# A two-layer cross-attention kernel on one core: GpSimd issues the five transfers of the inputs' statistics and transposed layouts, and normalises x and context apart

## The chip, the cores and the metric

The kernel runs on one core of one Trainium2 chip. The metric is the device time of one execution in microseconds (us), lower is better; given is the median of several runs. Engines are named as the profile names them: PE (TensorE), DVE (VectorE), ACT (ScalarE), POOL (GpSimd) and SP (SyncE, which here only issues DMA transfers). SPq and POOLq stand for transfers that these two issue.

## What is computed

64 independent sequences of 128 tokens by 256 features (`x`), each with a context of the same shape and one conditioning vector, in float32. Three attention layers of 16 heads (16 wide) and one MLP follow each other; between the layers stand layer norms:

```
xq  = (1+scale_q[n])  * layernorm(x[n])   + shift_q[n]      # layer 0: both inputs are normalised
xkv = (1+scale_kv[n]) * layernorm(ctx[n]) + shift_kv[n]
x   = x + attention(xq @ Wq, xkv @ Wk, xkv @ Wv) @ Wp
xm  = layernorm(x) * (1+sc_sa[n]) + sh_sa[n]
x   = x + g_sa[n] * self_attention(xm)                      # layer 1
x   = x + attention(layernorm(x), ctx[n])                   # layer 2: the raw context
xm  = layernorm(x) * (1+sc_ff[n]) + sh_ff[n]
x   = x + g_ff[n] * (gelu(xm @ fc1) @ fc2)
```

The change concerns `layernorm(x[n])` and `layernorm(ctx[n])` of layer 0 for the sequences from n = 2 on.

## The kernel before

All sequences run through one software pipeline of 207 slots, written out as a loop over slots on every engine. A new sequence enters every three slots, and layer l of sequence n is five slots behind layer l-1, so that in the middle of the run each slot holds one task of each kind, of different sequences and layers. Every engine works through its own list of a slot in the order in which it is written; semaphores carry the dependences. Slots are named below by their remainder by three: in a slot of **kind 1** PE also computes the whole first MLP product (`fc1`), in kind 2 and kind 0 half of the second one (`fc2`) each. A slot is counted from its first `scores` matmul on PE (L921, `ps_x<-kp,qp`).

What each slot does around the change, in the order of its list:

- PE: `scores` (waits until the padded copies `qp` and `kp` of the slot before have landed), the projections of q and k (L936), the output projection (L957), v (L950), the transposed scores (L969), MLP parts (L1013, L1023), the transposes of the normalised rows `hn` (L986), and the product with the probabilities (L997).
- ACT copies q and k out of PSUM (L637). SP then issues four transfers that pad them, `pad_q` (L386, L387) and `pad_k` (L393, L394); the `scores` of the next slot need all four. After them SP stores the row maxima (L405), waits until these have landed and spreads them (L410, `pad_max`), and writes the ones (L398, `pad_ones`, written at the head of the next slot).
- POOL moves the attention's output (L567, L568, two transfers), computes `rstd` (L539, which DVE's `hn`, L797, waits for) and a residual with its bias (L546).

The inputs of sequence n are prepared ahead of slot 3n. DVE takes mean and variance of the rows in token layout (`input_stats`), POOL computes the reciprocal deviation (L520, L526), and DVE turns the small table by 32x32 blocks (`turn_stats`, L746). The table is then stored to DRAM (L428, 16 KB) and, once it has landed, spread to all partitions by two transfers with a broadcast source (L433, 128 KB each); x and the context come a second time, in a transposed layout, through two loads (L421, L416, 128 KB each). POOL normalises both (four operations, `normalize_inputs`, L555 and L559) and ACT scales them into `xT` and `cT` (L594).

All five of these transfers are issued by SP, in its list between other transfers: the store and the spread at the end of a slot of kind 1 (`spread_stats`, at slot 3n-2) ahead of the store of a finished output (L445), with SP's wait for the landing of the first between them; the two loads (`load_transposed`) at the head of a slot of kind 2, ahead of that slot's `pad_q`. `normalize_inputs` runs at the end of POOL's list in the slot of kind 2 (3n-1), once rows and transposed inputs have landed.

Of the kernel before, what the change touches and what calls it, by code (L numbers as in the profile page):

```python
# [25 lines left out]
ALU = mybir.AluOpType  # L26
AX = mybir.AxisListType

P = 128
D = 256  # L30
KT = D // P
# [11 lines left out]
BY_TOKEN = 2  # L43
SPLIT = B - 3
RAW = 6
# [27 lines left out]
def single(p, slot):  # L73
    n, off = divmod(slot - p, STEP)
    return n if off == 0 and 0 <= n < B else None


def task_i(slot):
    return single(0, slot)
# [18 lines left out]
def task_a(slot):  # L98
    return layered(5, slot)
# [28 lines left out]
def inputs_ahead(slots, slot):  # L128

    n = single(-slots, slot)  # L130
    return n if n is not None and n >= BY_TOKEN else None
# [11 lines left out]
def build(nc, a, out):  # L143
    with ExitStack() as ctx:
# [5 lines left out]
        def sem(name):  # L150
            return ctx.enter_context(nc.semaphore(name))
# [35 lines left out]
        xrT = ring(2, "xrT", [P, KT, P])  # L187
        crT = ring(RAW, "crT", [P, KT, P])
# [7 lines left out]
        in_stT = sb("in_stT", [P, 32])  # L196
        in_rows = ring(2, "in_rows", [P, 4, P])
        in_ve = sb("in_ve", [P, 2])
        in_hn = sb("in_hn", [P, 2, D])
        in_hnT = in_hn[:, :, :].rearrange("p j (t q) -> p j t q", t=KT)  # L200
# [59 lines left out]
        in_h_ready = sem("in_h_ready")  # L260
        in_st_turned = sem("in_st_turned")
        in_st_stored = sem("in_st_stored")
        in_centred = sem("in_centred")
        xb0_ready = sem("xb0_ready")
        t0_done = sem("t0_done")
        t0_copied = sem("t0_copied")
# [20 lines left out]
        v_done = sems("v_done", 3)  # L287
# [57 lines left out]
        def after(eng, sem_, x):  # L345
            if x > 0:
                eng.wait_ge(sem_, x)
# [9 lines left out]
        def _(sp):  # L357
# [52 lines left out]
                sp.dma_start(qp[l][HD:P:32, :, :].bitcast(F32),  # L410
                             max_dram[slot % 2].rearrange("(c g) q -> g c q", g=G)[:, 0:C4]).then_inc(m_padded[l], 16)

            def load_context(n):

                after(sp, v_done[2], n - RAW + 1)
                sp.dma_start(crT[n % RAW][:, :, :], a["ctx_T"][n].rearrange("(t p) q -> p t q", p=P))\  # L416
                    .then_inc(crT_loaded[n % RAW], 16)

            def load_transposed(n):
                sp.wait_ge(in_h_ready, n - 1)  # L420
                sp.dma_start(xrT[n % 2][:, :, :], a["x_T"][n].rearrange("(t p) q -> p t q", p=P)).then_inc(xrT_loaded[n % 2], 16)  # L421
                load_context(n)

            def spread_stats(n):

                sp.wait_ge(in_st_turned, n - BY_TOKEN + 1)
                after(sp, in_rows_loaded[n % 2], 32 * (n // 2 - 1))
                sp.dma_start(in_dram[n % 2].rearrange("j (k i) -> k j i", k=4), in_stT[:, :]).then_inc(in_st_stored, 16)  # L428
                sp.wait_ge(in_st_stored, 16 * (n - BY_TOKEN + 1))
                sp.wait_ge(in_h_ready, n - 1)  # L430
                for r, j in ((0, 0), (2, 4)):
                    step = 2 - r // 2
                    sp.dma_start(in_rows[n % 2][:, r:r + 2, :],  # L433
                                 in_dram[n % 2][j:j + step + 1:step, :].unsqueeze(0).to_broadcast([P, 2, P]))\
                        .then_inc(in_rows_loaded[n % 2], 16)

            def load_gate(n):
                after(sp, y_gated, n - 4)
                after(sp, xb_ready[2], n - 4)
# [7 lines left out]
            for slot in range(SLOTS):  # L447
                if task_b(slot - 1):
                    pad_ones(*task_b(slot - 1))
                if slot == 3:  # L450
                    store_gates()
                if single(8, slot) is not None and single(8, slot) < BY_TOKEN:
                    load_context(single(8, slot))
                if inputs_ahead(4, slot) is not None:
                    load_transposed(inputs_ahead(4, slot))
                n = single(1, slot)
                if n is not None and n + 2 < B:
                    sp.wait_ge(in_h_ready if n < BY_TOKEN else in_stat_done, n + 1)
                    sp.wait_ge(xb0_ready, n + 1)
                    load_inputs(n + 2)  # L460
                if task_b(slot) and slot != B1:
                    pad_q(slot, *task_b(slot))
                    pad_k(slot, *task_b(slot))
                if task_c(slot):
                    store_max(slot, *task_c(slot))
                    pad_max(slot, *task_c(slot))
                if slot == 2:
                    pad_q(B1, *task_b(B1))
                    pad_k(B1, *task_b(B1))
                if single(4, slot) is not None:  # L470
                    load_gate(single(4, slot))
                if inputs_ahead(2, slot) is not None:
                    spread_stats(inputs_ahead(2, slot))
                if task_y(slot) is not None:
                    store(task_y(slot))
            for j in range(2):
# [3 lines left out]
        def _(pool):  # L480
# [48 lines left out]
            def input_base(n):  # L529
                pool.wait_ge(xc_loaded[n % 2], 32 * (n // 2 + 1))  # L530
                after(pool, y_ready, n - 6)
                nc.gpsimd.tensor_tensor(xb[n % 7][:, :], x_in[n % 2][:, :], rows[:, RP0, :], ALU.add)\
                    .then_inc(xb0_ready, 1)

            def norm_step(slot, n, l):
                s = slot % 2
                pool.wait_ge(ve_ready[l], n + 1)
                after_task(pool, h_ready, task_a(slot - 2))
                nc.gpsimd.tensor_tensor(rstd[s][:, :], ve[s][:, :], eps_pow[:, 2, 0:1], ALU.pow)\  # L539
                    .then_inc(rstd_ready[l], 1)  # L540
                if l == 0:
                    pool.wait_ge(gate_loaded[n % 5], 16 * (n // 5 + 1))
                pool.wait_ge(x_ready[l], n + 1)
                pool.wait_ge(h_ready[l], n + 1)
                bias = (gate[n % 5][:, 1, :], rows[:, RCA, :], gate[n % 5][:, 3, :])[l]
                nc.gpsimd.tensor_tensor(xb[n % 7][:, :], xres[s][:, :], bias, ALU.add).then_inc(xb_ready[l], 1)  # L546

            def normalize_inputs(n):
                means, rstds = in_rows[n % 2][:, 0:2, :], in_rows[n % 2][:, 2:4, :]
                pool.wait_ge(in_rows_loaded[n % 2], 32 * (n // 2))  # L550
                pool.wait_ge(xrT_loaded[n % 2], 16 * (n // 2))
                pool.wait_ge(crT_loaded[n % RAW], 16 * (n // RAW + 1))
                pool.wait_ge(t0_copied, n)
                for j, raw in enumerate((xrT[n % 2], crT[n % RAW])):
                    nc.gpsimd.tensor_tensor(in_hnT[:, j, :, :], raw[:, :, :], means[:, j:j + 1, :].to_broadcast([P, KT, P]),  # L555
                                            ALU.subtract).then_inc(in_centred, 1)
                for j in range(2):
                    pool.wait_ge(in_centred, 2 * (n - BY_TOKEN) + j + 1)
                    last_op = nc.gpsimd.tensor_tensor(in_hnT[:, j, :, :], in_hnT[:, j, :, :],  # L559
                                                      rstds[:, j:j + 1, :].to_broadcast([P, KT, P]), ALU.mult)  # L560
                last_op.then_inc(in_h_ready, 1)

            def move_attention(slot, n, l):

# [7 lines left out]
            for slot in range(SLOTS):  # L572
                if task_n(slot):
                    move_attention(slot - 1, *task_n(slot))
                if task_i(slot) is not None:
                    input_base(task_i(slot))
                if task_a(slot):
                    norm_step(slot, *task_a(slot))
                if slot in (1, 2):
                    input_rstd(slot)  # L580
                if inputs_ahead(5, slot) is not None and slot > 1:
                    input_rstd(inputs_ahead(5, slot))
                if inputs_ahead(1, slot) is not None:
                    normalize_inputs(inputs_ahead(1, slot))
                load_weights(slot)

        @block.scalar
        def _(act):
# [11 lines left out]
            def inputs_copy(slot, n):  # L600
                if n == 0:
                    act.wait_ge(modtab_ready, NSS)
                if n < BY_TOKEN:
                    act.wait_ge(t0_done, n + 1)
                    x_and_c = Y0[:, :].rearrange("p (j t q) -> p j t q", j=2, t=KT)
                else:
                    act.wait_ge(in_h_ready, n + 1)
                    x_and_c = in_hnT
                xt_free(slot)
                for t in range(KT):  # L610
                    modulate(xT[slot % 2], x_and_c[:, 0, t, :], n, M_SCQ, M_BQ, t)
                for t in range(KT):
                    last_op = modulate(cT, x_and_c[:, 1, t, :], n, M_SCKV, M_BKV, t)
                last_op.then_inc(t0_copied, 1)
# [507 lines left out]
```

## Time and profile before

| | |
|---|---|
| median of 3 runs | 2054.16 us (2041.5 to 2066.74) |
| the profiled execution | 2040.48 us, of which 2038.7 us is the span from the first to the last instruction |
| mean granted TensorE clock | 0.949 of full speed |
| busy, share of the span | PE 92%, DVE 71%, ACT 62%, POOL 37% |
| DMA queues | SP's 198.3 MB, POOL's 29.7 MB |

The busy shares are averages over a start of 198 us with half-filled slots, a long regular stretch and a tail. Transfers count as no engine's busy time: SP's queue is read from the timeline and from the waits, not from this table.

### The profile page before, as it was taken

The numbers are of one execution on the slowest core, as the hardware profiler recorded it, in microseconds if no ns is written. First come the engines' busy times: TensorE is split into PE (matmuls) and PEld (weight loads), VectorE is DVE, ScalarE is ACT, GpSimd is POOL, SyncE is SP. The second block draws the span as 40 slices with busy tenths as digits, with TensorE's granted clock in tenths as the row PEclk, the third lists the DMA queues.
The fourth block names the chain that finished last, engine by engine and source line by source line (L and its number), as shares of the span: only waits on it lengthen the run. The fifth ranks groups of instructions, "written<-read, shape, count | busy, mean of one in ns | idle before, by whom it ended". The sixth has DMA issues, their size and how long they took to land.

```text
span 2038.7 us, 63331 instructions
## 1 busy us (share of the span) xinstructions
PE 1882.2 (92%) x24530; PEld 1667.5 (82%) x24530; DVE 1445.7 (71%) x2522; ACT 1273.4 (62%) x2687; POOL 764.1 (37%) x1237
## 2 busy tenths in 40 slices
PE   5689999999999999999999999999999999999986
PEld 5568888888888888888888888888888888888876
DVE  3467677677777777767867767777777778777752
ACT  1337566567666666656766666666666677666653
POOL 2333343344344344334334333344434434343320
PEclk8679899899999999989999999999999999999988
DMA  6333333344334334333333333333433433333310
GB/s 214 110 118 118 101 121 116 106 126 129 111 108 126 103 120 125 118 98 123 119 114 119 121 103 114 108 120 119 124 101 117 126 120 121 115 121 108 97 49 27
DMA packets 256417, 231.97 MB, mean 114 GB/s; under 512 B 62136, under 2 KB 238968, under 8 KB 255992
## 3 DMA queue, kind: packets, MB, share of 16 engines
q1 hardware_dynamic: 242504, 198.26, 32.0%
q0 software_dynamic: 13616, 29.65, 4.1%
q8 instruction: 199, 3.26, 0.7%
q14 instruction: 98, 0.80, 0.1%
HBM read 93.87 MB, written 12.81 MB: 52 GB/s over the span
## 4 chain that ended last, share of the span: by engine, by line
PE 72%; DMA 11%; SPq 8%; issue 5%; DVE 2%; ACT 1%; POOL 0%; ACTq 0%; DVEq 0%
PE ps_y L936 19%; PE ps_y L1023 9%; PE ps_y L1013 9%; PE ps_x L969 8%; PE ps_y L997 7%; PE ps_y L957 7%; PE ps_y L950 6%; PE ps_x L921 5%; DMA qp<-q 5%; DMA in_scratch<-in_stT 3%; DMA max_scratch<-nmT 2%; SPq L386 2%; PE ps_y L986 2%; SPq L393 1%; SPq L433 1%
## 5 line engine op out<-in xcount | busy, mean ns | idle before, releaser
L760 DVE TENSOR_REDUCE nm<-ps_x 128x16 f32<-128x2048 f32 x192 | 440.3, 2293 | 249.2 <-PE ps_x L921 249.2
L645 ACT ACTIVATE prob<-ps_x 128x1024 f32<-128x1024 f32 x384 | 372.3, 1022 | 275.9 <-PE ps_x L969 275.9
L637 ACT ACTIVATE q<-ps_y,cols 128x128 f32<-128x128 f32 x384 | 120.2, 364 | 368.0 <-PE ps_y L936 368.0
L752 DVE RECIPROCAL rsum<-o_sum 128x256 f32<-128x256 f32 x192 | 333.3, 1736 | 20.8 <-DMA o_sum<-att 20.5
L567 POOL DMA_DIRECT2D o_sum<-att x192 | 112.3, 585 | 563.5 <-ACT o_sum L655 552.7
L539 POOL TENSOR_TENSOR rstd<-ve,eps_pow 128x1 f32<-128x1 f32 x192 | 108.0, 563 | 522.1 <-DVE ve L791 522.1
L1023 PE MATMUL ps_y<-w_fc,hT 128*128 128x128 f32 x2048 | 271.4, 281 | 3.4 <-DVE v L809 2.0
L1013 PE MATMUL ps_y<-mlpT,w_fc 128*128 128x128 f32 x2048 | 262.7, 283 | 0.9 <-ACT mlpT L594 0.9
L1023 PEld LDWEIGHTS ps_y<-w_fc,hT 128*128 128x128 f32 x2048 | 242.8, 191 | 19.2 <-issue 3.0
L1013 PEld LDWEIGHTS ps_y<-mlpT,w_fc 128*128 128x128 f32 x2048 | 245.2, 196 | 9.1 <-ACT mlpT L594 1.3
L936 PE MATMUL ps_y<-xT,w_q 128*128 128x128 f32 x1536 | 245.5, 308 | 4.2 <-ACT cT L594 3.2
L969 PEld LDWEIGHTS ps_x<-qp,kp 17*128 17x128 f32 x6144 | 191.3, 188 | 69.0 <-issue 69.0
L969 PE MATMUL ps_x<-qp,kp 17*128 17x128 f32 x6144 | 228.2, 285 | 4.2 <-DVE nm L760 3.3
L921 PE MATMUL ps_x<-kp,qp 16*128 16x128 f32 x3072 | 133.8, 291 | 102.3 <-issue 59.3
L921 PEld LDWEIGHTS ps_x<-kp,qp 16*128 16x128 f32 x3072 | 108.0, 193 | 143.7 <-issue 102.5
L957 PE MATMUL ps_y<-w_o,oT 128*128 128x256 f32 x768 | 215.2, 406 | 8.8 <-DVE oT L755 8.4
L936 PEld LDWEIGHTS ps_y<-xT,w_q 128*128 128x128 f32 x1536 | 205.9, 208 | 19.8 <-issue 4.9
L997 PE MATMUL ps_y<-prob,v 128*32 128x128 f32 x6144 | 210.2, 277 | 5.6 <-ACT prob L645 5.5
L997 PEld LDWEIGHTS ps_y<-prob,v 128*32 128x32 f32 x6144 | 156.2, 110 | 34.3 <-issue 16.0
L957 PEld LDWEIGHTS ps_y<-w_o,oT 128*128 128x128 f32 x768 | 143.3, 208 | 22.6 <-DVE oT L755 9.7
L663 ACT ACTIVATE hT<-ps_y,cols 128x128 f32<-128x128 f32 x512 | 139.8, 382 | 9.1 <-PE ps_y L1013 8.4
L654 ACT COPY att<-ps_y 128x512 f32<-128x512 f32 x192 | 115.1, 600 | 38.0 <-PE ps_y L997 37.9
(93 smaller groups left out, 2851.1 us busy)
## 6 DMA issues: line engine op xcount, KB each, us to landing
gate<-gates_scratch SPq DMA_DIRECT2D x64, 512.0 KB, 3.7
qp<-q SPq DMA_DIRECT2D x192, 128.0 KB, 2.1
kp<-k SPq DMA_DIRECT2D x192, 128.0 KB, 2.2
o_sum<-att POOLq DMA_DIRECT2D x384, 64.0 KB, 1.9
qp<-q SPq DMA_DIRECT2D x192, 112.0 KB, 2.2
kp<-k SPq DMA_DIRECT2D x192, 112.0 KB, 2.3
in_rows<-in_scratch SPq DMA_DIRECT2D x124, 128.0 KB, 3.1
x_in<-in_x SPq DMA_DIRECT2D x64, 128.0 KB, 2.1
```

Source lines behind the costliest of these rows:

```text
L645: nc.scalar.activation(prob[:, :, 2 * e:2 * e + 2, :], x_of[:, :, 2 * e:2 * e + 2, :], ACT.Exp, scale=SCALE).then_inc(done[l], 1)
L663: last_op = nc.scalar.activation(hT[:, m, :], src[:, j * P:(j + 1) * P], ACT.Gelu_apprx_tanh, bias=cols[:, FC1B + m:FC1B + m + 1])
L752: nc.vector.reciprocal(flat(rsum[:, :, :]), o_and_sum[:, 1, :]).then_inc(sum_inverted[l], 1)
L760: nc.vector.tensor_reduce(nm[slot % 2][:, 0:H].rearrange("p (c g) -> p g c", g=G), x_of, AX.X, ALU.max, negate=True).then_inc(max_done[l], 1)
L921: last_op = nc.tensor.matmul(x_of[:, g, c, :], qp[l][r, c, :], kp[l][r, c, :], start=True, stop=True)
L936: last_op = nc.tensor.matmul(Y0[:, c0 + m * P:c0 + (m + 1) * P], w[:, t, m * P:(m + 1) * P], tile[:, t, :], start=t == 0, stop=t == KT - 1)
L950: last_op = nc.tensor.matmul(Y2[:, 0:D], src[:, t, :], w_v[l][:, t, :], start=t == 0, stop=t == KT - 1)
L957: last_op = nc.tensor.matmul(Y3[:, 0:D], oT[(slot - 1) % 2][:, t, :], w_o[l][:, t, :], start=t == 0, stop=t == KT - 1)
L969: last_op = nc.tensor.matmul(x_of[:, g, c, :], kp[l][r, c, :].bitcast(F32), qp[l][r, c, :].bitcast(F32), start=True, stop=True)
L997: last_op = nc.tensor.matmul(Y1[32 * g:32 * g + 32, c0:c0 + P], flat(v[l][:, 8 * t + 2 * g + e, :, :]), prob[:, g, 2 * e + t, :], start=Tr ...
L1013: last_op = nc.tensor.matmul(dst[:, j * P:(j + 1) * P], w_fc1[:, t, m * P:(m + 1) * P], mlpT[:, t, :], start=t == 0, stop=t == KT - 1)
L1023: last_op = nc.tensor.matmul(Y2[:, D + c0:D + c0 + P], hT[:, m, :], w_fc2[:, m, c0:c0 + P], start=m == 0, stop=m == MT - 1)
```

## The change

SP no longer issues any of the five transfers. On POOL, for sequence n:

- slot 3n-4 (kind 2), last in the list: `store_stats`, the 16 KB store, which waits for DVE's `turn_stats` of the same slot;
- slot 3n-3 (kind 0): `spread_stats`, the two 128 KB spreads, between the input's bias addition (`input_base`) and `rstd`; it begins with the wait for the store's landing. After `rstd` and the residual: `load_transposed`, the two 128 KB loads;
- slot 3n-2 (kind 1), last: `normalize_input(n, 0)`, the two operations on x;
- slot 3n-1 (kind 2), ahead of the next `store_stats`: `normalize_input(n, 1)`, the two operations on the context.

The sizes and sources of the transfers stay. ACT gets one more semaphore to wait for ahead of its scaling (x and context are counted apart). The core of the diff:

```
             for slot in range(SLOTS):                                  # sync
...
-                if single(8, slot) is not None and single(8, slot) < BY_TOKEN:
-                    load_context(single(8, slot))
-                if inputs_ahead(4, slot) is not None:
-                    load_transposed(inputs_ahead(4, slot))
...
-                if inputs_ahead(2, slot) is not None:
-                    spread_stats(inputs_ahead(2, slot))
...
+            def store_stats(n):                                        # gpsimd
+                pool.wait_ge(in_st_turned, n - BY_TOKEN + 1)
+                after(pool, in_rows_loaded[n % 2], 32 * (n // 2 - 1))
+                nc.gpsimd.dma_start(in_dram[n % 2].rearrange("j (k i) -> k j i", k=4), in_stT[:, :]).then_inc(in_st_stored, 16)
+            def spread_stats(n):
+                pool.wait_ge(in_st_stored, 16 * (n - BY_TOKEN + 1))
+                after(pool, in_h_ready, n - 1)
+                for r, j, step in ((0, 0, 2), (2, 4, 1)):
+                    nc.gpsimd.dma_start(in_rows[n % 2][:, r:r + 2, :],
+                                        in_dram[n % 2][j:j + step + 1:step, :].unsqueeze(0).to_broadcast([P, 2, P]))\
+                        .then_inc(in_rows_loaded[n % 2], 16)
...
                 if task_i(slot) is not None:
                     input_base(task_i(slot))
+                if inputs_ahead(3, slot) is not None:
+                    spread_stats(inputs_ahead(3, slot))
                 if task_a(slot):
                     norm_step(slot, *task_a(slot))
...
+                if inputs_ahead(3, slot) is not None:
+                    load_transposed(inputs_ahead(3, slot))
...
+                if inputs_ahead(2, slot) is not None:
+                    normalize_input(inputs_ahead(2, slot), 0)
                 if inputs_ahead(1, slot) is not None:
-                    normalize_inputs(inputs_ahead(1, slot))
+                    normalize_input(inputs_ahead(1, slot), 1)
+                if inputs_ahead(4, slot) is not None:
+                    store_stats(inputs_ahead(4, slot))
...
+                    act.wait_ge(x_normal, n - BY_TOKEN + 1)
                     act.wait_ge(in_h_ready, n + 1)
```

SP's list from the last transfers of a slot of kind 1 (`pad_max`, the gate rows) to the first pad of the slot of kind 2, in the kernel before:

```order
L410 DMA qp_1<-max_scratch0 4x4x128
L440 DMA gate_2<-gates_scratch 128x1024
L428 DMA in_scratch0<-in_stT 4x32x32
L433 DMA in_rows_0<-in_scratch0 128x2x128
L433 DMA in_rows_0<-in_scratch0 128x256
L445 DMA out_x<-y_1 128x256
L398 DMA kp_0<-ones_row 4x512
L421 DMA xrT_1<-in_x_T 128x2x128
L416 DMA crT_5<-in_ctx_T 128x2x128
L386 DMA qp_2<-q32_1 128x256
```

The same place in the changed kernel (its L412 is `pad_max`, L418 the gate rows, L423 the output's store, L400 the ones, L388 the first pad):

```order
L412 DMA qp_1<-max_scratch0 4x4x128
L418 DMA gate_2<-gates_scratch 128x1024
L423 DMA out_x<-y_1 128x256
L400 DMA kp_0<-ones_row 4x512
L388 DMA qp_2<-q32_1 128x256
```

Between the gate rows and the first pad two transfers are left of seven.

POOL's list from `rstd` of a slot of kind 2 to the residual of the slot of kind 0, in the kernel before:

```order
L539 TENSOR_TENSOR rstd_1<-ve_1,eps_pow 128x1
L546 TENSOR_TENSOR xb_4<-xres_1,gate_2 128x256
L555 TENSOR_TENSOR in_hn<-xrT_0,in_rows_0 128x256
L555 TENSOR_TENSOR in_hn<-crT_4,in_rows_0 128x256
L559 TENSOR_TENSOR in_hn<-in_hn,in_rows_0 128x256 x2
L567 DMA o_sum_1<-att_1 64x256
L568 DMA o_sum_1<-att_1 64x256
L532 TENSOR_TENSOR xb_6<-x_in_0,rows 128x256
L539 TENSOR_TENSOR rstd_0<-ve_0,eps_pow 128x1
```

The same place in the changed kernel, from the context's normalisation on (L556, L559; L536 is the store of the statistics, L543 their spread, L511 `rstd`, L528 and L523 the loads):

```order
L556 TENSOR_TENSOR in_hn<-crT_3,in_rows_1 128x256
L559 TENSOR_TENSOR in_hn<-in_hn,in_rows_1 128x256
L536 DMA in_scratch0<-in_stT 4x32x32
L567 DMA o_sum_0<-att_0 64x256
L568 DMA o_sum_0<-att_0 64x256
L504 TENSOR_TENSOR xb_6<-x_in_1,rows 128x256
L543 DMA in_rows_0<-in_scratch0 128x2x128
L543 DMA in_rows_0<-in_scratch0 128x256
L511 TENSOR_TENSOR rstd_1<-ve_1,eps_pow 128x1
L518 TENSOR_TENSOR xb_1<-xres_1,gate_2 128x256
L528 DMA xrT_0<-in_x_T 128x2x128
L523 DMA crT_4<-in_ctx_T 128x2x128
```

Ahead of `rstd` in the slot of kind 0 there are now two issues more, behind a wait for the store's landing; the two operations on x have gone to the end of the slot of kind 1 (not shown).

## Rows read from the trace of the kernel before

**Rows 1.** Windows: us, busy by engine (PE, PEld, DVE, ACT, POOL), clock, DMA, GB/s.

```profile
198.30:1900.78 1702.48, 1618.74 (x21641) 1439.98 (x21637) 1271.32 (x2202) 1127.01 (x2379) 671.02 (x1075) 0.97 0.38 116
```

**Rows 2.** Windows of single slots: kinds 2 and 0; then kinds 1, 2, 0.

```profile
1011.17:1023.46 12.29, 8.70 (x126) 7.66 (x123) 7.00 (x12) 7.67 (x16) 7.21 (x11) 1.00 0.51 163
1023.46:1033.73 10.27, 10.27 (x122) 9.08 (x122) 6.88 (x11) 4.21 (x10) 1.30 (x2) 0.83 0.18 54
1900.78:1911.19 10.41, 10.41 (x139) 9.41 (x140) 7.54 (x13) 7.71 (x19) 2.41 (x4) 1.00 0.22 69
1911.19:1919.81 8.62, 8.62 (x126) 7.62 (x122) 6.73 (x11) 6.59 (x14) 2.40 (x4) 1.00 0.48 149
1919.81:1928.43 8.62, 8.62 (x126) 7.58 (x122) 6.97 (x11) 4.96 (x10) 2.42 (x4) 1.00 0.26 78
```

**Rows 3.** What PE waited for from 198.3 to 1900.78, first row: us, times, longest.

```profile
PE ps_x L921 <- issue: 48.3, 39, 3.6
```

**Rows 4.** What SP's queue waited for in the same stretch, one row.

```profile
SPq L433 <- DMA in_scratch<-in_stT: 140.6, 57, 3.5
```

**Rows 5.** Timeline, kind 2 slot from 1011.17: start, us, engine, line, operation.

```profile
1011.44 0.54 SPq L428 DMA_DIRECT2D in_scratch<-in_stT  x1
...
1013.86 0.63 ACT L637 ACTIVATE q<-ps_y,cols 128x128 f32<-128x128 f32 x2 [1.15 <-PE ps_y L936]
...
1014.39 0.89 SPq L433 DMA_DIRECT2D in_rows<-in_scratch  x2
...
1015.33 1.78 SPq L445 DMA_DIRECT2D out_x<-y  x1
...
1018.83 0.52 SPq L386 DMA_DIRECT2D qp<-q  x1
...
1023.46 0.67 PE L921 MATMUL ps_x<-kp,qp 16*128 16x128 f32 x16 [3.60 <-issue]
```

**Rows 6.** Timeline, the kind 2 slot from 1911.19, with no statistics to spread.

```profile
1911.91 2.29 DVE L760 TENSOR_REDUCE nm<-ps_x 128x16 f32<-128x2048 f32 x1 [0.53 <-PE ps_x L921]
...
1914.53 0.53 SPq L386 DMA_DIRECT2D qp<-q  x1
...
1916.99 0.60 SPq L394 DMA_DIRECT2D kp<-k  x1
...
1917.31 0.73 POOL L546 TENSOR_TENSOR xb<-xres,gate 128x256 f32<-128x256 f32 x1 [0.62 <-DVE hn L797]
...
1919.81 0.67 PE L921 MATMUL ps_x<-kp,qp 16*128 16x128 f32 x16
```

**Rows 7.** Timeline, a kind 0 slot from 1833.93 to 1842.55, and the row after.

```profile
1834.77 0.74 POOL L532 TENSOR_TENSOR xb<-x_in,rows 128x256 f32<-128x256 f32 x1
...
1838.62 0.16 DVE L791 TENSOR_TENSOR ve<-mv,eps_pow 128x1 f32<-128x1 f32 x1
...
1839.45 0.41 DVE L797 TENSOR_SCALAR hn<-xres,mv,rstd 128x256 f32<-128x256 f32 x1 [0.33 <-POOL rstd L539]
...
1841.23 0.38 PE L986 MATMUL ps_y<-consts,hn 128*128 128x128 f32 x2
...
1843.27 2.29 DVE L760 TENSOR_REDUCE nm<-ps_x 128x16 f32<-128x2048 f32 x1 [0.95 <-PE ps_x L921]
```

**Rows 8.** Timeline, POOL in the kind 0 slot from 1919.81.

```profile
1921.32 0.57 POOL L567 DMA_DIRECT2D o_sum<-att  x1 [3.28 <-ACT o_sum L655]
```

**Rows 9.** Single lines, all executions: POOL's issues, then DVE's product (ns min/median/max).

```profile
L492 POOL DMA_DIRECT2D w_q<-in_L_xcond_qkv_w x1: 735/735/735, 15.7 to 15.7; - x1
...
L567 POOL DMA_DIRECT2D o_sum<-att x192: 545/577/616, 41.0 to 2015.2; - x192
...
L755 DVE TENSOR_TENSOR oT<-o_sum,rsum x192: 424/426/935, 50.9 to 2019.4; 128x256 f32<-128x256 f32 x192
```

**Rows 10.** DMA issues: tile, count, KB each, median us to landing.

```profile
kp<-k SPq DMA_DIRECT2D x192, 112.0 KB, 2.3
in_rows<-in_scratch SPq DMA_DIRECT2D x124, 128.0 KB, 3.1
```

More of the change, by code:

```diff
@@ L262, in build @@
         in_st_stored = sem("in_st_stored")
-        in_centred = sem("in_centred")
+        x_centred = sem("x_centred")
+        c_centred = sem("c_centred")
+        x_normal = sem("x_normal")
         xb0_ready = sem("xb0_ready")
@@ L411, in pad_max @@
                              max_dram[slot % 2].rearrange("(c g) q -> g c q", g=G)[:, 0:C4]).then_inc(m_padded[l], 16)
[L413 to L435, printed above, removed]
             def load_gate(n):
@@ L546, in norm_step, with load_context, load_transposed @@
                 nc.gpsimd.tensor_tensor(xb[n % 7][:, :], xres[s][:, :], bias, ALU.add).then_inc(xb_ready[l], 1)
-            def normalize_inputs(n):
-                means, rstds = in_rows[n % 2][:, 0:2, :], in_rows[n % 2][:, 2:4, :]
+            def load_context(n):
+                after(pool, v_done[2], n - RAW + 1)
+                nc.gpsimd.dma_start(crT[n % RAW][:, :, :], a["ctx_T"][n].rearrange("(t p) q -> p t q", p=P))\
+                    .then_inc(crT_loaded[n % RAW], 16)
+            def load_transposed(n):
+                after(pool, x_normal, n - BY_TOKEN - 1)
+                nc.gpsimd.dma_start(xrT[n % 2][:, :, :], a["x_T"][n].rearrange("(t p) q -> p t q", p=P))\
+                    .then_inc(xrT_loaded[n % 2], 16)
+                load_context(n)
@@ L550, in normalize_inputs, with normalize_input @@
+            def normalize_input(n, j):
+                rows_n, centred, raw = in_rows[n % 2], (x_centred, c_centred)[j], (xrT[n % 2], crT[n % RAW])[j]
                 pool.wait_ge(in_rows_loaded[n % 2], 32 * (n // 2))
-                pool.wait_ge(xrT_loaded[n % 2], 16 * (n // 2))
-                pool.wait_ge(crT_loaded[n % RAW], 16 * (n // RAW + 1))
                 pool.wait_ge(t0_copied, n)
-                for j, raw in enumerate((xrT[n % 2], crT[n % RAW])):
-                    nc.gpsimd.tensor_tensor(in_hnT[:, j, :, :], raw[:, :, :], means[:, j:j + 1, :].to_broadcast([P, KT, P]),
-                                            ALU.subtract).then_inc(in_centred, 1)
@@ L557, in normalize_inputs @@
[L557 to L561, printed above, removed]
+                if j == 0:
+                    pool.wait_ge(xrT_loaded[n % 2], 16 * (n // 2))
+                else:
+                    pool.wait_ge(crT_loaded[n % RAW], 16 * (n // RAW + 1))
@@ new lines, in normalize_input @@
+                nc.gpsimd.tensor_tensor(in_hnT[:, j, :, :], raw[:, :, :], rows_n[:, j:j + 1, :].to_broadcast([P, KT, P]),
+                                        ALU.subtract).then_inc(centred, 1)
+                pool.wait_ge(centred, n - BY_TOKEN + 1)
+                nc.gpsimd.tensor_tensor(in_hnT[:, j, :, :], in_hnT[:, j, :, :],
+                                        rows_n[:, 2 + j:3 + j, :].to_broadcast([P, KT, P]), ALU.mult)\
+                    .then_inc((x_normal, in_h_ready)[j], 1)
@@ L576, in _ @@
                     input_base(task_i(slot))
+                if inputs_ahead(3, slot) is not None:
+                    spread_stats(inputs_ahead(3, slot))
                 if task_a(slot):
                     norm_step(slot, *task_a(slot))
+                if single(8, slot) is not None and single(8, slot) < BY_TOKEN:
+                    load_context(single(8, slot))
+                if inputs_ahead(3, slot) is not None:
+                    load_transposed(inputs_ahead(3, slot))
                 if slot in (1, 2):
```

## The prediction

> **What bounds the kernel now.** I read the windows first. In the long regular stretch, from 198.30 to 1900.78, PE is busy for 1618.74 of 1702.48 us [rows 1], so PE sets the time and what can be won is its idle time, 83.7 us, and the time it loses at a lower clock: at a granted 0.97 that is 0.03 of 1702, or 51 us (43 to 60, as the column is rounded). Together 135 us. The waits say where the idle time sits: ahead of `scores`, L921, the largest row being 48.3 us in 39 waits, put down to "issue", that is, to no engine but to a queue [rows 3].
>
> The windows of single slots say which slots. Undisturbed, kinds 1, 2 and 0 take 10.41, 8.62 and 8.62 us, with PE busy throughout at full clock; the slot of kind 2 from 1011.17 takes 12.29 with PE busy for 8.70 of it, and the slot of kind 0 behind it takes 10.27 at a granted clock of 0.83, that is, partly at 1.2 instead of 2.4 GHz, for the same work [rows 2]. The stretch has 170 slots (slots 20 to 189): 57 of kind 2, 57 of kind 0, 56 of kind 1. Undisturbed they would take 114 x 8.62 + 56 x 10.41 = 1565.6 us, and 1702.5 - 1565.6 = 137 us agrees with the 135 above. That is 2.4 us for each of 57 sequences, all of it in kinds 2 and 0.
>
> The timeline gives the cause. In the slot from 1011.17 ACT has q ready at 1014.49, but SP issues the first pad at 1018.83, 4.3 us later, and `scores` starts after 3.60 us of idle PE. What SP does in between is the inputs' business: the store of the statistics at 1011.44, the wait for its landing until 1014.39, the two spreads, the output's store, which took 1.78 us to issue behind them, and the two loads [rows 5]. The wait occurs 57 times with a mean of 140.6 / 57 = 2.47 us and a longest of 3.5 [rows 4]. The slot from 1911.19 has the same compute work and no statistics to spread: its first pad goes out 3.34 us into the slot instead of 7.66, and PE waits for nothing [rows 6, 2].
>
> **The change part by part.** *SP's queue.* Store, wait, spreads and loads leave it; the output's store and the ones remain, as in the slot of rows 6. So the first pad of kind 2 should go out 3.3 us into the slot, kind 2 should take 8.62, and kind 0, no longer behind a long idle time of PE, its 8.62 at full clock. Worth: up to 137 us; it can't be a loss by itself, since nothing is added to SP.
>
> *The start.* Six sequences (n = 2 to 7) have their statistics spread before slot 20. At 2.4 us each that is at most 14 us, but the half-filled slots have other waits, and POOL's weight loads now stand behind the new waits; between 0 and 14 I take 7.
>
> *Issues on POOL.* Two spreads and two loads; the nearest rows are a weight load of 256 pieces, 0.735 us, and the attention's move of 64 pieces, 0.577 us [rows 9]. I take 0.735 for each of the four (they have 256 pieces, one of the spreads 128) and 0.58 for the store: 3.5 us a sequence. POOL is busy for 671.0 / 56.7 = 11.8 us a sequence [rows 1], so 15.3 of some 27.7. In amount that is free; it counts only where someone waits behind it.
>
> *Kind 2 on POOL.* The residual ends at 1918.04, 6.85 into the slot [rows 6]; two operations on the context, 0.73 to 0.9 each, and the store's issue follow, to 8.9 to 9.3. Behind the store stand the next slot's moves, which start 1.51 into it [rows 8], at 10.1: no delay. Its wait for `turn_stats` costs nothing, as DVE writes that table right after `hn`.
>
> *Kind 0 on POOL*, the place that matters, since `rstd` stands behind the wait and the two spreads. The moves start at 1.51 and take 1.12, the bias addition 0.74 [rows 8, 7], so POOL reaches the wait at 3.37. The store, issued by 9.3 at the latest, lands 2.5 to 3.5 us later by SP's wait [rows 4], that is 2.8 to 4.2 into the next slot. The spreads then end at 4.84 to 5.65. The variance for `rstd` is there at 1838.78, 4.85 into its slot [rows 7]. So `rstd` comes 0 to 0.8 us late. PE needs `hn` only at 1841.23, 1.37 us after it is ready, and DVE has 0.95 us of idle time before its next row maximum [rows 7]. That cover takes all of it: cost 0. The loads, behind the residual, end near 8.3, again ahead of the next moves.
>
> *x in kind 1.* Two operations at the end of POOL's list now run beside DVE's product, L755, whose normal 426 ns goes up to 935 where POOL's normalisation runs beside it now [rows 9]. DVE's idle time ahead of the following row maximum is 0.53 us [rows 6], so 0.5 us fits: cost 0, at worst a few tenths. Normalising waits for ACT's last read of the buffer, one slot earlier: nothing. ACT's new wait is for something a slot and a half old: nothing.
>
> *Pads beside spreads in kind 0.* Here the cover is thin. In the undisturbed slot the last pad is issued at 1916.99, lands 2.3 us later at about 1919.3, and is needed at 1919.81: 0.5 us [rows 6, 10]. In kind 0 the spreads' 256 KB will now be in flight at the same moment, through the same DMA engines. A spread lands in 3.1 us where a pad takes 2.3 [rows 10]; if pads became as slow, PE would wait 0.3 us, and with a further 0.7, 1.0 us. Between 0 and 1.0 I take 0.2, as the spreads are issued ahead of the last pads and mostly gone by then: 57 x 0.2 = 11 us.
>
> *Sum.* The profiled execution took 2040.5 us (span 2038.7 and 1.8 around it): 2040.5 - 137 - 7 + 11 = 1907 us. The median of the runs, 2054.2, is 13.7 above it and the runs scatter by 25. What varies between them should be just these late pads and lowered clocks, so I do not carry the 13.7 over; 2% of this kernel, about 41 us, is what a measurement tells from no change.
>
> **The rivals.** *Pads late in kind 0.* The stall moves from kind 2 to kind 0: 1.0 us for each of 57 sequences in place of the 0.2, so 1907 - 11 + 57 = 1953. For it: a cover of 0.5 us only. Against: there is room on the DMA engines, which a slot of kind 0 uses for 0.18 to 0.26 of the time where the disturbed one of kind 2 uses 0.51 [rows 2]. Chance 0.14.
>
> *The clock stays.* If the lowered clock had another cause than PE's idle time, the 51 us stay: 1958. Against: it is 1.00 in the disturbed slot itself and 0.83 only in the slot behind its 3.60 us of idle PE [rows 2, 5]. Chance 0.07.
>
> *It does not do what it says.* The first pad stays late for another reason, such as the gate rows (512 KB) ahead of it in SP's queue: 2040. Against: the slot of rows 6 has them too. Chance 0.03.
>
> *Slower.* DVE and POOL hold each other up: L755 shows it in one direction, 935 ns [rows 9]. If POOL's issues were held by DVE too, the spreads in kind 0 would keep `rstd` back. With one of them held for an operation as long as the row maximum, 2.29 us [rows 6], and the late store, `rstd` is 0.8 + 2.29 = 3.1 us late; 1.7 of it is past PE's cover of 1.37, and idle times like this bring the lowered clock back, 51 / 57 = 0.9 a sequence. 57 x 2.6 = 148 us, and 1907 + 148 = 2055. It decides from about 2.9 us of lateness on, where idle time and clock eat up the 2.4 us a sequence. Against: 192 issues of the move on POOL took 545 to 616 ns, not one longer, with DVE busy for most of the time [rows 9]. Chance 0.05, half of it beyond 2081.
>
> The Trainium skill, page "SBUF — State Buffer", section on its two separate sides, speaks for this rival: a transfer issued from GpSimd needs its descriptors written through a port shared with VectorE, and while VectorE runs an operation in a two-port mode they are not written. By that rule the issues would stretch to the end of such an operation; the longest issue in this trace is no sign of it, and no row here shows an operation in that mode.
>
> **How the numbers follow.** Forecast 1907 with a chance of 0.70; the rivals 0.14, 0.07, 0.03 and 0.05, and 0.01 for the unforeseen. The lower end is 2040.5 - 137 - 14, or 1889, less half a percent of scatter: 1880. The upper takes in the late pads and the lowered clock: 1960. Faster by over 2% (below 2000) are the forecast, the first two rivals and the unforeseen, 0.92; the third and half of the fourth are within 2%, 0.05; slower 0.03.
>
> **What would show it.** In the changed profile: the first pad of kind 2 about 3.3 us into its slot; kinds 2 and 0 at 8.6 to 8.8 us; a granted clock of 0.99 or more in the regular stretch, and less than 15 us of idle PE ahead of L921 there; no waits of SP for the store; POOL waiting for it under 0.8 us in kind 0; `hn` at most 0.8 us later and PE's L986 not waiting for it. I am wrong if PE idles ahead of `scores` in kind 0, or at L986, or if the clock falls without an idle PE.

## The result and the profile after

The changed kernel takes 1934.9 us (median of 4 runs, 1929.2 to 1945.3) against 2049.1 before (now also of 4 runs): a ratio of 0.944, 95% interval [0.936, 0.951]. Ratios, here and below, are of fast runs alone; two runs of the kernel before, of 2059.6 and 4503.5 us in the second and third group of experiments, were slow and stand outside them. The profiled execution took 1945.3 us (span 1943.5), 95 below the one before, where 133 had been forecast.

The windows of the profile after, in the order of [rows 1, 2] (us, busy by engine: PE, PEld, DVE, ACT, POOL; clock, DMA share, GB/s): a slot of kind 2, the slot of kind 0 behind it, a slow one of kind 0 with the kind 1 behind it, and last the regular stretch from slot 20 to 189.

```profile
455.46:464.08 8.62, 8.62 (x127) 7.62 (x123) 7.28 (x12) 6.59 (x14) 4.15 (x7) 1.00 0.40 130
464.08:473.15 9.07, 8.69 (x127) 7.61 (x123) 6.88 (x12) 5.74 (x13) 6.17 (x10) 1.00 0.45 123
262.73:273.78 11.05, 8.69 (x127) 7.61 (x124) 6.88 (x12) 7.34 (x16) 6.24 (x11) 1.00 0.41 111
273.78:285.77 11.99, 11.99 (x139) 10.95 (x139) 8.45 (x17) 5.98 (x14) 4.65 (x8) 0.86 0.34 95
197.90:1806.10 1608.20, 1577.77 (x21644) 1402.85 (x21640) 1279.61 (x2202) 1126.73 (x2378) 851.17 (x1353) 0.99 0.41 123
```

The stretch fell from 1702.5 us [rows 1] to 1608.2. PE's idle time in it fell from 83.7 to 30.4, and the granted clock rose from 0.97 to 0.99. Kind 2 now takes its undisturbed 8.62 us. What is left sits in kind 0: 9.07 instead of 8.62 in the typical slot, 11.05 in a bad one, and the slot behind the bad one has the lowered clock, 0.86.

What PE, SP and POOL waited for in this stretch (us, times, longest), to be held against [rows 3, 4]:

```profile
PE ps_x L932 <- issue: 26.9, 41, 2.4
```

```profile
SPq L388 <- ACT q L648: 330.9, 166, 3.4
SPq L412 <- DMA max_scratch<-nmT: 285.0, 170, 3.4
SPq L423 <- DVE y L832: 79.1, 57, 2.3
SPq L400 <- DMA kp<-k: 8.8, 9, 1.4
```

```profile
POOL in_rows L543 <- DMA in_scratch<-in_stT: 5.3, 9, 1.0
```

SP's 57 waits for the statistics' store are gone; SP now waits for ACT's q ahead of nearly every first pad (166 of 170), which means that its queue is ahead of the work. POOL took over the wait and hardly feels it: 5.3 us in 9 of 57 sequences.

The timeline of the two slots shows both. Columns: start us, us, engine, line, operation, and in brackets the idle time before it. First kind 2, the slot that answers to [rows 5]; `scores` of the slot before it, L932, stands ahead:

```profile
455.46 0.67 PE L932 MATMUL ps_x<-kp,qp 16*128 16x128 f32 x16
455.67 0.35 SPq L423 DMA_DIRECT2D out_x<-y  x1
456.07 0.56 SPq L400 DMA_DIRECT2D kp<-ones_row  x1
...
458.80 0.52 SPq L388 DMA_DIRECT2D qp<-q  x1
```

The first pad goes out 3.34 us into the slot; it was 7.66 in [rows 5]. Then kind 0, which answers to [rows 7]:

```profile
464.08 0.67 PE L932 MATMUL ps_x<-kp,qp 16*128 16x128 f32 x16
...
467.35 1.29 POOL L543 DMA_DIRECT2D in_rows<-in_scratch  x2
...
467.42 0.52 SPq L388 DMA_DIRECT2D qp<-q  x1
...
469.01 0.56 POOL L511 TENSOR_TENSOR rstd<-ve,eps_pow 128x1 f32<-128x1 f32 x1 [0.37 <-DVE ve L802]
...
469.28 0.59 SPq L396 DMA_DIRECT2D kp<-k  x1
...
469.61 0.41 DVE L808 TENSOR_SCALAR hn<-xres,mv,rstd 128x256 f32<-128x256 f32 x1 [0.34 <-POOL rstd L511]
...
473.15 0.67 PE L932 MATMUL ps_x<-kp,qp 16*128 16x128 f32 x16 [0.38 <-issue]
```

`rstd` is not late here: POOL still waits 0.37 us for the variance, and `hn` starts 5.53 us into the slot, as before (5.52 in [rows 7]). But POOL's first spread and SP's first pad go out within 0.07 us of each other, the last pad is issued at 5.20 us into the slot, in good time, and `scores` of the next slot is late all the same.

The rows of the `kp` pads say why: issue, then the time from issue to landing of the `kp` pads in this slot.

```profile
L396 SPq DMA_DIRECT2D kp<-k x1: 592/592/592, 469.3 to 469.3; - x1
DMA to landing us min/median/max: 3.8/3.8/3.8
```

A pad takes 3.8 us to land here; 2.3 is its median over the kernel before [rows 10]. Issued at 469.3 it lands at 473.1, and PE starts at 473.15. Over all 57 slots of kind 0 in the stretch the last of the four pads lands 8.98 us into the slot (median), 0.36 us past the undisturbed 8.62.

### The profile page after: what moved, and what is told of

The parts are those of the page before. It is cut to its first block, busy times and chain, and to the rows that moved or that the text cites. A ratio compares the mean times of both kernels' runs of the same rounds, so it can differ in the third digit from the quotient of the medians.

```text
span 1943.5 us, 63331 instructions
## 1 busy us (share of the span) xinstructions
PE 1835.0 (94%) x24530; PEld 1625.0 (84%) x24530; DVE 1454.9 (75%) x2522; ACT 1273.4 (66%) x2687; POOL 967.7 (50%) x1549
## 4 chain that ended last, share of the span: by engine, by line
PE 91%; DVE 3%; issue 3%; DMA 2%; ACT 1%; SPq 0%; POOL 0%; ACTq 0%; DVEq 0%
PE ps_y L947 20%; PE ps_y L1024 13%; PE ps_y L1034 12%; PE ps_x L980 11%; PE ps_y L1008 10%; PE ps_y L968 8%; PE ps_y L961 8%; PE ps_x L932 6%; PE ps_y L997 2%; DMA qp<-q 1%; DVE nm L771 1%; DVE rsum L763 1%; DMA gates_scratch<-gates 0%; PE ps_x L883 0%; POOL rstd L511 0%
## 5 line engine op out<-in xcount | busy, mean ns | idle before, releaser
L511 POOL TENSOR_TENSOR rstd<-ve,eps_pow 128x1 f32<-128x1 f32 x192 | 107.9, 562 | 357.0 <-DVE ve L802 356.8
L947 PE MATMUL ps_y<-xT,w_q 128*128 128x128 f32 x1536 | 231.3, 296 | 3.6 <-ACT cT L604 2.6
L968 PE MATMUL ps_y<-w_o,oT 128*128 128x256 f32 x768 | 203.6, 389 | 9.6 <-DVE oT L766 9.3
L947 PEld LDWEIGHTS ps_y<-xT,w_q 128*128 128x128 f32 x1536 | 193.7, 198 | 18.7 <-issue 4.9
L932 PEld LDWEIGHTS ps_x<-kp,qp 16*128 16x128 f32 x3072 | 105.1, 189 | 94.8 <-issue 87.8
L932 PE MATMUL ps_x<-kp,qp 16*128 16x128 f32 x3072 | 130.7, 286 | 53.7 <-issue 40.8
L968 PEld LDWEIGHTS ps_y<-w_o,oT 128*128 128x128 f32 x768 | 134.5, 196 | 21.5 <-DVE oT L766 10.4
```

The lines of the kernel that those rows point to most:

```text
L932: last_op = nc.tensor.matmul(x_of[:, g, c, :], qp[l][r, c, :], kp[l][r, c, :], start=True, stop=True)
L947: last_op = nc.tensor.matmul(Y0[:, c0 + m * P:c0 + (m + 1) * P], w[:, t, m * P:(m + 1) * P], tile[:, t, :], start=t == 0, stop=t == KT - 1)
L968: last_op = nc.tensor.matmul(Y3[:, 0:D], oT[(slot - 1) % 2][:, t, :], w_o[l][:, t, :], start=t == 0, stop=t == KT - 1)
```

## The experiments

Each kernel ran four times, and one of these runs is the profiled one. The experiments form three groups, each on a chip of its own, where the kernel before ran too: e1, e2, e6 and e5 (kernel before 2067.5 us), e0, e8, e3 and e4 (2036.8), e10, e9 and e7 (2050.5). For every profile the table gives the regular stretch (from `scores` of slot 20 to that of slot 190; undisturbed it is the prediction's 1565.6) and, of what exceeds that, the part in each kind, from the starts of `scores` in all 170 slots.

| kernel | median us | ratio to before | stretch us | kind 2 | kind 0 | kind 1 |
|---|---|---|---|---|---|---|
| before | 2049.1 | | 1702.5 | 86.4 | 50.2 | 0.3 |
| changed | 1934.9 | 0.944 [0.936, 0.951] | 1608.2 | 1.6 | 32.9 | 8.1 |
| e1_spread_late | 1905.3 | 0.922 [0.915, 0.928] | 1571.6 | 4.5 | 1.5 | 0.0 |
| e2_loads_early | 1948.5 | 0.942 [0.936, 0.948] | 1609.3 | 1.9 | 38.7 | 3.1 |
| e6_sp_elsewhere | 1906.2 | 0.921 [0.915, 0.927] | 1575.7 | 6.8 | 2.9 | 0.3 |
| e5_stats_on_pool | 1934.0 | 0.935 [0.929, 0.941] | 1601.2 | 3.7 | 28.7 | 3.2 |
| e0_changed_again | 1933.2 | 0.950 [0.944, 0.955] | 1597.6 | 1.3 | 27.5 | 3.2 |
| e8_loads_there | 1913.2 | 0.940 [0.934, 0.945] | 1576.1 | 2.5 | 6.3 | 1.6 |
| e3_spread_small | 1910.7 | 0.939 [0.933, 0.944] | 1576.0 | 1.5 | 7.3 | 1.6 |
| e4_loads_on_pool | 1933.2 | 0.948 [0.940, 0.956] | 1598.9 | 26.4 | 6.8 | 0.0 |
| e10_changed_third | 1936.2 | 0.945 [0.940, 0.951] | 1595.1 | 2.5 | 22.2 | 4.8 |
| e9_late_again | 1906.0 | 0.931 [0.925, 0.937] | 1569.6 | 2.4 | 1.4 | 0.2 |
| e7_together | 1944.6 | 0.950 [0.944, 0.956] | 1614.8 | 1.3 | 38.3 | 9.5 |

The ratios of different groups are not compared with each other, since the kernel before moves by 30 us between them; the changed kernel, at 1933 to 1936 us each time, moves by 3.

**Do the spreads make the pads of kind 0 late?** The theory: their 256 KB are in flight beside the pads, on the same DMA engines. The rivals: it is the loads, issued when the last pads land; or any work from POOL's queue.

e1_spread_late, on POOL:

```
                 if inputs_ahead(3, slot) is not None:
-                    spread_stats(...)      # ahead of norm_step (rstd, residual)
...
                     norm_step(slot, *task_a(slot))
+                    spread_stats(...)      # behind it
```

> The changed kernel with one move: in a slot of kind 0 POOL issues the two spreads behind rstd and the residual (6.8 to 8.3 us into the slot) instead of ahead of them; the loads follow. Theory A (the spreads in flight beside the pads of kind 0 make these land late): the first pad of kind 0 lands near 5.4 us into its slot again instead of 7.0, the 33 us that the slots of kind 0 lose and the 8 us of lowered clock behind them go, about 1905 us where the changed kernel takes about 1940. Theory B (the loads at 6.8 to 8.3 meet the last pads): nothing is won, 1935 to 1945, since now spreads and loads both come there. Theory C (any transfer from POOL's queue costs the pads, wherever it stands): 1935 to 1945.

e2_loads_early, on POOL:

```
-                if inputs_ahead(3, slot) is not None:       # kind 0
-                    load_transposed(inputs_ahead(3, slot))
                 if inputs_ahead(4, slot) is not None:       # kind 2, end of the list
                     store_stats(inputs_ahead(4, slot))
+                    load_transposed(inputs_ahead(4, slot))
```

> The changed kernel with one move: POOL issues the two loads at the end of the slot of kind 2, behind the store of the statistics, instead of in kind 0. Theory A (spreads): kind 0 stays as in the changed kernel, first pad landing near 7.0, about 1940. Theory B (loads): kind 0 falls back to 8.62, about 1905. Theory C: no difference, about 1940.

e1 took 1905.3 us: the loss of kind 0 fell from 32.9 to 1.5 and the lowered clock went with it. e2 took 1948.5 and kept the loss, 38.7. So it is the spreads and not the loads, and the queue that they are issued from is not to blame by itself, as e1 issues the same five transfers from POOL. The rows of the last pad in the same slot of e1 (slot 48, as above):

```profile
L396 SPq DMA_DIRECT2D kp<-k x1: 592/592/592, 459.3 to 459.3; - x1
DMA to landing us min/median/max: 2.1/2.2/2.3
```

With the spreads out of the way the pads land in 2.1 to 2.3 us instead of 3.8. The last pad of kind 0 then lands 7.46 us into the slot (median of 57), 1.2 us ahead of the undisturbed end: this is the pads' **cover**, the lateness that PE does not notice. In the changed kernel they land 1.5 us later, which is more. The regular stretch of e1 has PE busy for all but 4 us, at full clock:

```profile
195.80:1767.40 1571.60, 1567.23 (x21640) 1394.33 (x21636) 1280.36 (x2202) 1125.17 (x2378) 852.26 (x1353) 1.00 0.42 125
```

**Would any 256 KB do it, and is it the bytes?**

e8_loads_there exchanges the two in kind 0 (`load_transposed` ahead of `norm_step`, `spread_stats` behind it):

```
-                    spread_stats(...)      # ahead of norm_step
+                    load_transposed(...)
                     norm_step(slot, *task_a(slot))
-                    load_transposed(...)   # behind it
+                    spread_stats(...)
```

> The changed kernel with loads and spreads exchanged in the slot of kind 0: POOL issues the two loads ahead of rstd, the two spreads behind the residual. Theory A1 (any 256 KB in flight beside the pads of kind 0 delays them): kind 0 loses some 30 us as in the changed kernel, 1930 to 1945. Theory A2 (it is the spreads themselves, whose 256 KB are read over and over from the same few DRAM rows): the loads cost little there, 1905 to 1915.

e3_spread_small:

```
-                    nc.gpsimd.dma_start(in_rows[n % 2][:, r:r + 2, :],
-                                        in_dram[n % 2][j:j + step + 1:step, :]...to_broadcast([P, 2, P]))
+                    nc.gpsimd.dma_start(in_rows[n % 2][:, r:r + 2, 0:32],
+                                        in_dram[n % 2][j:j + step + 1:step, 0:32]...to_broadcast([P, 2, 32]))
```

Not shown: the rows are filled with ones at the start. The kernel leaves out the statistics of 96 of the 128 tokens, so it does not compute the same output, and only its times count.

> The changed kernel with spreads of a quarter of the bytes: each writes only the first 32 of 128 columns of its two rows on every partition (the other 96 keep a constant, so the normalised inputs are not the reference's); as many transfers, and 256 pieces each. If the bytes in flight (or the size of the pieces) delay the pads, the loss of kind 0 falls from 33 us to under 10: 1905 to 1915. If it is the number of pieces, or POOL's issue ahead of rstd, it stays: 1930 to 1945.

Loads in the spreads' place cost kind 0 6.3 us, spreads of a quarter of the bytes 7.3, whole spreads in the same place 22 to 33 (three profiles of the changed kernel). The `kp` pads of the same slot 48, first in e8, then in e3:

```profile
L396 SPq DMA_DIRECT2D kp<-k x1: 592/592/592, 462.2 to 462.2; - x1
DMA to landing us min/median/max: 2.6/2.7/2.9
```

```profile
L396 SPq DMA_DIRECT2D kp<-k x1: 592/592/592, 461.6 to 461.6; - x1
DMA to landing us min/median/max: 2.9/2.9/2.9
```

So the choice was put too sharply: in this slot loads delay the pads too, by some 0.5 us, and small spreads by 0.7, but that is within the cover of 1.2 us; whole spreads delay them by 1.6, which is not. The bytes of the spreads matter, or the size of their pieces, which e3 cuts along with them: three quarters less removes most of the loss. Why 256 KB of spread delay more than 256 KB of load is open: the spreads read the same few DRAM rows again and again, but nothing here separates that from the order of packets in the engines.

**Was it POOL's queue, or SP's order?** e6_sp_elsewhere is the kernel before with SP issuing all five, in other places (`store_stats` is the first half of `spread_stats`):

```
-                if inputs_ahead(4, slot) is not None:
-                    load_transposed(inputs_ahead(4, slot))     # head of kind 2
...
                     load_gate(single(4, slot))
+                if inputs_ahead(3, slot) is not None:          # end of kind 0
+                    store_stats(inputs_ahead(3, slot))
+                    load_transposed(inputs_ahead(3, slot))
                 if inputs_ahead(2, slot) is not None:          # end of kind 1
                     spread_stats(inputs_ahead(2, slot))        # wait for the store, two spreads
```

> The kernel before, with all five transfers still issued by SP, in other places of its list: store and loads at the end of a slot of kind 0, the spreads one slot later at the end of kind 1, so that no wait and only few issues stand ahead of the pads; x and context normalised together on POOL in kind 2 as before. If the gain comes from what stood ahead of the pads in SP's list: the first pad of kind 2 goes out at 3.3 us and the time is 1900 to 1945, like the changed kernel or, by theory A, some 30 us below it, since no spread is in flight beside the pads of kind 0. If it comes from POOL's own queue: about 2040.

It took 1906.2 us. SP's queue in e6, from the end of a slot of kind 1 into kind 2:

```profile
1000.02 0.39 SPq L443 DMA_DIRECT2D gate<-gates_scratch  x1
1000.51 0.91 SPq L436 DMA_DIRECT2D in_rows<-in_scratch  x2
1001.47 0.41 SPq L448 DMA_DIRECT2D out_x<-y  x1
1001.93 0.56 SPq L398 DMA_DIRECT2D kp<-ones_row  x1
1004.59 0.53 SPq L386 DMA_DIRECT2D qp<-q  x1
```

The spreads follow the gate rows at once, and SP is idle for 2.1 us ahead of the first pad. So the gain of the change needs no other issuer: it comes from what stood and waited ahead of the pads in SP's queue. The Trainium skill, page "DMA: Bandwidth & Descriptors", section on issuing engines not being separate DMA queues, says that DMAs of all issuers run on the same 16 DMA engines and interleave, and that several issuers save only the time of issue. e1 against the changed kernel agrees with the first half: transfers of POOL's queue delay SP's pads by 1.6 us. As to the second, e6 wins as much without another issuer.

**What is each half worth?**

e5_stats_on_pool keeps `load_transposed` on SP, at the head of kind 2 as before; store and spreads are on POOL as in the changed kernel.

> The statistics' half of the change alone: POOL issues the store and the spreads as in the changed kernel, SP keeps the two loads at the head of the slot of kind 2. The output's store, the ones and the two loads take some 2.2 us of issue on SP, less than the 3.3 us until q is ready, so the first pad of kind 2 still goes out at 3.3. By theory A kind 0 is as in the changed kernel (33 us lost); the loads are now in flight beside the pads of kind 2, whose cover is 1.1 us: 1935 to 1960. By theory B kind 0 is free: about 1910.

e4_loads_on_pool moves only `load_transposed` to POOL (kind 0); `spread_stats` with its wait stays on SP at the end of kind 1, and both inputs are normalised in kind 2.

> The loads' half of the change alone: POOL issues the two loads in kind 0, SP keeps store, wait and spreads as in the kernel before, and x and context are normalised together in kind 2. SP's list ahead of the pads of kind 2 becomes shorter by the two issues, 0.9 us of the 1.65 by which the first pad is late there (median issue 4.98 us into the slot, 3.34 undisturbed): the pads still come late in most sequences. By the prediction's view that the whole list ahead of the pads counts, about half of the gain: a ratio of 0.955 to 0.975 to the kernel before. If the wait alone were the cause: hardly any gain, over 0.98.

e5 lost 28.7 us in kind 0 and almost nothing in kind 2, as expected by the theory of the spreads. e4 missed its expectation: 0.948 where 0.955 to 0.975 was expected. Either half alone takes as long as the whole change. The rows of e4 show it: from slot 47, of kind 2, which starts at 451.64, SP's first pad goes out 3.95 us into the slot.

```profile
453.27 1.12 SPq L424 DMA_DIRECT2D in_rows<-in_scratch  x2
454.44 0.43 SPq L436 DMA_DIRECT2D out_x<-y  x1
454.92 0.57 SPq L400 DMA_DIRECT2D kp<-ones_row  x1
455.59 0.53 SPq L388 DMA_DIRECT2D qp<-q  x1
```

That is the median too (3.94): 0.6 us late, where the kernel before is 1.64 late. PE notices only what exceeds the cover. In kind 2 the last pad lands 1.2 us ahead of the undisturbed end in the changed kernel, 0.1 us past it in e4 and 1.5 us past it in the kernel before (medians). Removing the loads alone wins 1.4 of these 2.6 us, and the 1.2 that are left lie almost wholly inside the cover. So PE's loss in kind 2 falls from 86 to 26; idle times of over 1.2 us occur in 9 slots of kind 2 where it was 38, and the loss of kind 0, behind them, falls from 50 to 7. The other half of the change can't save this again, and in the whole change it brings its own loss in kind 0.

**Is normalising apart needed?** e7_together:

```
-                if inputs_ahead(2, slot) is not None:
-                    normalize_input(inputs_ahead(2, slot), 0)
                 if inputs_ahead(1, slot) is not None:
+                    normalize_input(inputs_ahead(1, slot), 0)
                     normalize_input(inputs_ahead(1, slot), 1)
```

> The changed kernel without its last part: x and context are normalised together in kind 2, all else stays. The store of the statistics then comes some 1.5 us later, at about 10 us after the start of a slot of 8.6, and lands so late that the spreads end some 1.5 to 2 us later and rstd of kind 0 with them. By the prediction's covers (1.37 us ahead of PE's transposes, 0.95 us of idle DVE) up to 1 us of it reaches PE: 1940 to 1990, with PE waiting at the transposes. If the covers are larger than read, or the split is of no use: as the changed kernel, 1925 to 1945.

> The changed kernel a third time, as the measure for the other two on the same chip: 1925 to 1945.

1944.6 us against 1936.2 of the changed kernel beside it. That lies in both of the expected ranges, and the reason given for the first did not occur: PE never waits at the transposes, `rstd` starts 5.25 us into kind 0 in the median instead of 4.94, only 0.3 late, as the store lands faster than SP's waits suggested (POOL waited for it once, 0.5 us). Its loss is again in kind 0, 38.3 us, with the lowered clock behind it, and PE waits ahead of `scores` only. A difference of 8 us at a scatter of 7 to 16 within each kernel settles nothing; the split is worth little at most.

**The best version.** e9_late_again is e1 beside the changed kernel:

> The version with the spreads behind the residual of kind 0 once more, now beside the changed kernel: 1900 to 1912, 20 to 35 us under it. If the difference between the earlier calls was one of chips, it is under 10 us.

1906.0 us (1904.9 to 1911.8) against 1936.2 (1933.7 to 1940.9) on the same chip, 1.6% below it and 0.931 [0.925, 0.937] of the kernel before. Its regular stretch, 1569.6 us, is within 4 us of the undisturbed 1565.6. The runs of the changed kernel that served as measures came as expected:

> The changed kernel once more, beside the others of this call on the same chip: 1925 to 1950.

## Why the prediction was nearly right, point by point

- **The bound and its size.** The 137 us were where the views put them. e1 gets to 1571.6 us of stretch, 131 below the 1702.5 before. Right.
- **Its own signs.** First pad, kind 2, clock, SP's waits and `hn` came out as written. Three did not: kind 0 takes 9.07 us in the median instead of 8.6 to 8.8, PE idles for 29.7 us ahead of `scores` instead of under 15, and POOL's longest wait for the store is 1.0 us instead of under 0.8, which cost nothing. PE idle ahead of `scores` in kind 0 is what the prediction had named as its being wrong.
- **SP's queue.** First pad of kind 2 at 3.34 us, kind 2 at 8.62, no waits for the store: right, and e6 shows that the order of the queue is the cause. What the prediction did not see is that either half would do (e4, e5), as only the lateness past the pads' cover costs anything.
- **The clock.** Granted 0.97 to 0.99, and 1.00 in e1. In the changed kernel it is lowered in five slots of the stretch, each of kind 1 and each behind a slot of kind 0 in which PE idled for 1.36 to 2.36 us, as in the rows above (11.05, then 0.86); three other slots of kind 0 with 1.52 to 2.0 us of idle PE had none behind them. The rival "the clock stays" is refuted.
- **`rstd` behind the wait and the spreads, cost 0.** Right, with more room than worked out: the store lands sooner than assumed, and `hn` is not later in the typical slot, at most 0.7 us later (6.27 us into kind 0). The rival "slower" had this as its place. POOL's issues were not held up by DVE, either: the moves after the change take 542 to 625 ns, the spreads 554 to 752.

```profile
L567 POOL DMA_DIRECT2D o_sum<-att x192: 542/561/625, 41.2 to 1920.0; - x192
...
L543 POOL DMA_DIRECT2D in_rows<-in_scratch x124: 554/639/752, 35.4 to 1773.5; - x124
...
DMA to landing us min/median/max: 3.2/3.7/5.7
```

- **Pads beside spreads in kind 0: this term was too small.** Taken: 0.2 us a sequence, 11 us. Measured: 32.9 us in kind 0, 0.58 a sequence, and 8.1 us of lowered clock in kind 1 behind it, 41 in all (27 to 41 over the three profiles of the changed kernel). The step that failed is "the spreads are issued ahead of the last pads and mostly gone by then". They go out at the same moment as the first pad, a spread lands only after 3.7 us (median), and the four pads, issued within 2 us, take 3.8 (median of kind 0). The mean DMA share did not tell: it is 0.45 in the slot from 464.08, so there is room by that measure, and the pads are late all the same.

  The numbers behind the bound were off as well, in opposite directions. A pad was priced as 0.8 us late (3.1 for 2.3), with 0.7 more at the very worst; the last pad is in fact 1.5 us late in the median, which is that worst case. The cover was taken as 0.5 us and is 1.2: it was read in a slot of kind 2 in which SP took 1.15 us to issue the third pad (over 0.9 us in 28 of the 170 slots). The slot of kind 0 right behind it has the common 0.54, and its last pad goes out 5.19 us into the slot instead of 5.80:

```profile
1915.80 1.15 SPq L393 DMA_DIRECT2D kp<-k  x1
1916.99 0.60 SPq L394 DMA_DIRECT2D kp<-k  x1
...
1924.41 0.54 SPq L393 DMA_DIRECT2D kp<-k  x1
1925.00 0.59 SPq L394 DMA_DIRECT2D kp<-k  x1
```

  With the price of 0.8 and the cover of 1.2 the term would have been zero. That the measured 0.58 lies between its 0 and its 1.0 is partly luck, as the two errors work against each other. The rival of late pads was priced at 1953; the truth lies between it and the forecast.
- **The start: 7 us taken, 0.4 measured** (slot 20 starts at 197.9 instead of 198.3). SP's queue does win something there, but POOL's first spread and loads now come in one bunch with six weight loads, and the store of the gate rows, which the input loads of sequence 3 wait for, lands in 8.53 us where it took 6.10. The piece of the chain of waits after:

```profile
39.48 8.53 DMA gates_scratch<-gates
```

  Slot 11 starts 8.1 us later than before (111.9 against 103.8), and until slot 20 that is won back. That the bunch causes the late landing was not tried alone.
- **The sum.** 41 - 11 = 30 for the pads and 7 for the start make 37 of the 38 us between the forecast 1907 and the profiled 1945. The median, 1935, is nearer: the profiled run is the slowest of its four.

## What to carry to other kernels

A queue that issues in order is read as a list with a clock: what stands ahead of the urgent transfer, above all a wait, and how much lateness its consumer can take; against such a cover savings do not add up, and half of them can give the whole gain. Before transfers go to another engine's queue, look whether a better place in the same queue does it, as in e6. And when bulk transfers are moved, place them by when their bytes fly, not by when their issuer is free: here 256 KB of spreads made transfers with 1.2 us of cover 1.5 us late. Read such a cover in many slots, not in one.

## What was not expected of the hardware

- Four pads of 112 to 128 KB land in 2.0 to 2.3 us each where no spread is issued beside them, and in 3.8 to 4.3 beside two spreads issued from another queue (slot 48 of e1 and of the changed kernel).
- The same 128 KB spread takes 3.1 us to land from SP's queue in the kernel before and 3.7 from POOL's in the changed one (medians). The queue is not shown to be the cause: from SP it takes 4.0 in e6, and from POOL 3.4 in e1, so that the place counts for as much.
- DVE's product L766, beside POOL's normalisation, goes up to 984 ns where alone it takes 426: the 74 of its 192 executions that no computing operation of POOL overlaps took 424 to 427. The Trainium skill, page "SBUF — State Buffer", section on its two separate sides, has it that a VectorE operation with two SBUF inputs and a GpSimd operation that reads SBUF block each other; the row agrees:

```profile
L766 DVE TENSOR_TENSOR oT<-o_sum,rsum x192: 424/426/984, 53.3 to 1924.2; 128x256 f32<-128x256 f32 x192
```
